# A vision kernel's beginning: image loads ahead of the weights, the sums of both first pairs together, the weights' preparation moved into and behind them

## The chip, the cores and the metric

The kernel runs on the 8 cores of one Trainium2 chip, each core with its own 16 of 128 images and without communication. The metric is the device time in microseconds of the slowest core. TensorE is the matrix engine (PE in the rows; PEld is its loading of weights), VectorE is DVE, ScalarE is ACT, GpSimd is POOL, and SyncE (SP) issues the DMAs.

## The reference

Three stages work on x of shape (128, 64, 64, 64): a tokenizer that attends inside patches of 4 x 4 pixels, a linear attention over tokens, and a feed-forward stage with causal attention and experts. Only the tokenizer matters here:

```python
x = features.reshape(b, c, h, 4, w, 4)
reduce_feats = x.mean((3, 5))...                 # one token for each patch
q = _ln(reduce_feats, ln_q_w, ln_q_b) @ Wq.T
kv = _ln(unf, ln_kv_w, ln_kv_b) @ Wkv.T          # unf: the 16 pixels of each patch
attn = softmax(q * scale . k);  aggre = attn . v
return reduce_feats + aggre @ proj_w.T + proj_b
```

## The kernel before

Images go through the tokenizer in pairs: 8 pairs for each core, two images side by side in 128 partitions, 4,096 pixels along the free axis. `X[t]` holds a pair's pixels (five buffers, named a_early and a_x in the rows). A pair is worked on in 8 chunks of 512 pixels. Each engine has a program of its own, written as a generator; a step(t) has 8 places p = 0 to 7, and what stands at a place is fixed by hand. Engines meet by counting semaphores, and each engine does its instructions in the order in which they are written.

For a pair t the query chain is: VectorE (for the first two pairs, `first_sums`, four quarters each) or GpSimd (later pairs) sums the pixels of each patch; `q_mean` (TensorE) averages over channels; `q_centre` (VectorE) subtracts; `q_squares` (ScalarE, a_csq) squares; `q_var` (TensorE); `q_log`, `q_rsd` (ScalarE); `q_norm` (GpSimd, a_xn); `q_affine` (ScalarE, a_xa); `q_project` (TensorE); `q_copy` (ScalarE, a_q). Beside it the pixels' variances: `mean_statistics` on X, `squares` on ScalarE in four quarters (into the single tile XSQ, a_early in the rows), `square_statistics` on XSQ, `copy_squares` (ScalarE, a_var), `variance` on GpSimd. In step(t), `keys_values` makes a chunk of keys at each place, and `products` on VectorE multiplies it with the query. For pair t+1 the places hold: p = 0 squares 0; p = 1 q_mean, squares 1 and 2; p = 2 q_centre, q_squares; p = 3 q_var, q_log; p = 4 mean_statistics; p = 5 squares 3; p = 6 square_statistics; p = 7 q_project, copy_squares.

XSQ ties pairs together: before its first quarter of pair t, ScalarE waits for the statistics of pair t-1:

```python
            elif h == 0:
                x_wait(act, t)
                wait(act, "stats_ready", t)
```

Ahead of step 0 stands a beginning. The tokenizer's weights (`wpack`, a_wsb, 258.5 KB) and constants (`cpack`, a_csb, 192 KB up to "spread") are folded: VectorE multiplies weights, two matmuls (L506, L507) and ScalarE copies make w_key, w_value and v_bias, and a third matmul (L510) with a last ScalarE instruction makes the projection's bias. The weights of the next phase (`linear_attention_weights`: bw_wsb 384 KB, bw_csb 128.5 KB) are prepared in between, by generators `prepare` on four engines: two small matmuls (L800, L802), two ScalarE copies into w_raw (L792, L793), a matmul (L806), its copy w_mid (L796), and VectorE's bw_ operations around them.

Of the kernel before, what the change touches and what calls it, by code (L numbers as in the profile page):

```python
# [104 lines left out]
def tokenize_phase(nc, functions, ctx, sem, S, banks, early_tiles, x, wpack, cpack, h1):  # L105
# [106 lines left out]
        return PROD[:, 512 * (c0 % PRODUCTS):512 * (c0 % PRODUCTS) + 512]  # L212

    def sync(sp, load_next):
        sp.dma_start(wsb[:], wpack).then_inc(S["consts_loaded"], 16)
        sp.dma_start(csb[:, 0:A_C["spread"]], cpack[:, 0:A_C["spread"]]).then_inc(S["consts_loaded"], 16)
        load_next(sp)

        def load(t):

            wait(sp, "v_ready", CHUNKS * (t - BUFFERS + 1))
            sp.dma_start(X[t % BUFFERS][:], x_view[t]).then_inc(x_loaded[t % BUFFERS], 16)

# [113 lines left out]

    def scalar(act, prepare_next):
        functions.load(Functions.LOGARITHM_EXPONENTIAL)
        act.wait_ge(S["consts_loaded"], 32)  # L340
        act.wait_ge(S["prep_pool"], 3)
        act.wait_ge(S["prep_pe"], 1)
        for i in (0, 64):
            nc.scalar.activation(w_key[i:i + 64, i:i + 64], pM[i:i + 64, 0:64], ACT.Copy).then_inc(S["prep_act"], 1)
            nc.scalar.activation(w_value[i:i + 64, 64 - i:128 - i], pM[i:i + 64, 64:128], ACT.Copy).then_inc(S["prep_act"], 1)
        act.wait_ge(S["prep_pe"], 2)
        nc.scalar.activation(v_bias[:], pB0[:, 0:1], ACT.Copy).then_inc(S["prep_act"], 1)
        act.wait_ge(S["prep_pe"], 3)
        act.wait_ge(S["prep_dve"], 4)
        nc.scalar.activation(proj_bias16[:], pB0[:, 2:3], ACT.Identity, bias=proj_b16[:]).then_inc(S["prep_act"], 1)  # L350
        act.wait_ge(S["prep_act"], 6)
        prepare = prepare_next(act)

        def squares(t, h):
# [92 lines left out]
        for h in range(4):  # L447
            squares(0, h)
        q_squares(0)
        next(prepare)  # L450
        q_log(0)
        q_rsd(0)
        next(prepare, None)
        q_affine(0)
        mean_squares(0)
        q_copy(0)
        copy_squares(0)

        def step(t):
            for p in range(CHUNKS):  # L460
                tv, j = value_turn(t, p)
                if p % 2 == 0 and has(tv):
                    copy_weights(tv, j)
                    copy_weights(tv, j + 1)
                if p == 0 and has(t - 3):
                    h1_copy(t - 3)
                if p == 0 and has(t + 1):
                    squares(t + 1, 0)
                if p == 1 and has(t + 1):
                    squares(t + 1, 1)  # L470
# [12 lines left out]
                if p == 4:  # L483
                    if has(t + 1):
                        q_rsd(t + 1)
                    if has(t):
                        pixel_rstd(t)
                if p == 5 and has(t + 1):
                    squares(t + 1, 3)
                    mean_squares(t + 1)  # L490
                if p == 6 and has(t + 1):
                    q_affine(t + 1)
                if p == 7 and has(t + 1):
                    copy_squares(t + 1)
                    q_copy(t + 1)
                yield
# [5 lines left out]

    def tensor(pe, prepare_next):
        pe.wait_ge(S["consts_loaded"], 32)
        pe.wait_ge(S["prep_dve"], 1)
        nc.tensor.matmul(pM[:, 0:128], c("centre", 128), kv_fold[:], start=True, stop=True).then_inc(S["prep_pe"], 1)  # L506
        nc.tensor.matmul(pB0[:, 0:1], w("wv_swapped", 128), w("lnkv_b", 1), start=True, stop=True).then_inc(S["prep_pe"], 1)  # L507
        pe.wait_ge(S["prep_act"], 5)
        pe.wait_ge(S["prep_dve"], 4)
        nc.tensor.matmul(pB0[:, 2:3], proj16[:], v_bias[:], start=True, stop=True).then_inc(S["prep_pe"], 1)  # L510
        pe.wait_ge(S["prep_act"], 6)
        prepare = prepare_next(pe)

        def by_halves(dst, weights, moving, halves):
# [103 lines left out]
            by_halves(pM[:, 256:512], proj16[:], AG[t % 2][:], SWAPPED).then_inc(S["pj_mm"], 1)  # L618

        q_mean(0)  # L620
        next(prepare)
        q_var(0)
        next(prepare)
        mean_statistics(0)
        square_statistics(0)
        q_project(0)
        next(prepare, None)

        def step(t):
# [25 lines left out]
        project(PAIRS - 1)  # L655

    def vector(dve, prepare_next):
        dve.wait_ge(S["consts_loaded"], 32)
        nc.vector.tensor_scalar(kv_fold[:], w("wkv", 128), w("lnkv_w", 1), None, ALU.mult).then_inc(S["prep_dve"], 1)
        nc.vector.tensor_scalar(lnq_w16[:], w("lnq_w", 1), 1.0 / 16, None, ALU.mult).then_inc(S["prep_dve"], 1)  # L660
        nc.vector.tensor_scalar(proj16[:], w("proj", 128), 16.0, None, ALU.mult).then_inc(S["prep_dve"], 1)
        nc.vector.tensor_scalar(proj_b16[:], w("proj_b", 1), 16.0, None, ALU.mult).then_inc(S["prep_dve"], 1)
        prepare = prepare_next(dve)

        def q_centre(t):
# [59 lines left out]

        for k in range(4):
            first_sums(0, k)
        q_centre(0)
        next(prepare)
        first_sums(1, 0)  # L730
        first_sums(1, 1)
        next(prepare, None)
        first_sums(1, 2)
        first_sums(1, 3)

        def step(t):
            for p in range(CHUNKS):
# [23 lines left out]
def linear_attention_weights(nc, sem, banks, tile, wpack, cpack):  # L761
# [18 lines left out]
    bias = tile("bias", [128, 256])  # L780
    b_mean = tile("b_mean", [128, 2])
    w_out16 = tile("w_out16", [128, 64])
    pQ = banks[0:3]
    S = {n: sem("b_" + n) for n in "consts_loaded prep_pe prep_act prep_dve".split()}

    def sync(sp):
# [2 lines left out]

    def scalar(act):  # L790
        act.wait_ge(S["prep_pe"], 1)
        nc.scalar.activation(w_raw[:, 192:256], pQ[0][:, 0:64], ACT.Copy).then_inc(S["prep_act"], 1)  # L792
        nc.scalar.activation(w_raw[:, 0:192], w("wqkv", 192), ACT.Copy).then_inc(S["prep_act"], 1)  # L793
        yield
        act.wait_ge(S["prep_pe"], 2)
        nc.scalar.activation(w_mid, pQ[1][:, 0:256], ACT.Copy, scale=1.0 / 16).then_inc(S["prep_act"], 1)  # L796

    def tensor(pe):
        pe.wait_ge(S["consts_loaded"], 32)
        nc.tensor.matmul(pQ[0][:, 0:64], wsb[0:64, B_W["wv_t"]:B_W["wv_t"] + 128], wsb[0:64, B_W["w_out"]:B_W["w_out"] + 64],  # L800
                         start=True, stop=True)
        nc.tensor.matmul(pQ[2][:, 0:64], wsb[0:64, B_W["bv_rep"]:B_W["bv_rep"] + 128], wsb[0:64, B_W["w_out"]:B_W["w_out"] + 64],  # L802
                         start=True, stop=True).then_inc(S["prep_pe"], 1)
        yield
        pe.wait_ge(S["prep_act"], 2)
        nc.tensor.matmul(pQ[1][:, 0:256], c("centre", 128), w_raw, start=True, stop=True).then_inc(S["prep_pe"], 1)  # L806
        yield
        pe.wait_ge(S["prep_dve"], 8)

    def vector(dve):  # L810
# [7 lines left out]
                                       ALU.mult, ALU.add).then_inc(S["prep_dve"], 1)  # L818
        nc.vector.tensor_copy(bias[:, 128:192], wsb[:, B_W["bias"] + 128:B_W["bias"] + 192]).then_inc(S["prep_dve"], 1)
        dve.wait_ge(S["prep_pe"], 1)  # L820
        nc.vector.tensor_tensor(bias[:, 192:256], pQ[2][:, 0:64], w("b_out", 64), ALU.add).then_inc(S["prep_dve"], 1)

        yield
        dve.wait_ge(S["prep_act"], 3)
# [1847 lines left out]
```

## Time and profile before

| what | value |
| --- | --- |
| median of 3 runs | 539.82 us (539.59 to 540.14) |
| the profiled execution | 538.87 us |
| its span, slowest core (core 0) | 536.5 us |
| spans of cores 0 to 7 | 536.5, 529.1, 535.9, 535.8, 536.3, 529.8, 536.3, 535.3 us |
| TensorE busy | 465.3 us (87%) |
| VectorE busy | 370.2 us (69%) |
| ScalarE busy | 298.6 us (56%) |
| GpSimd busy | 286.0 us (53%) |
| first matmul of the queries' chain | 16.37 us |
| end of the tokenizer's last output projection (core 0) | about 201 us |

All times in rows are from the start of the core's span. The time of the execution is larger than the span by what lies around it, 2.4 us. Engine names as above; L517 is line 517 of the program, and several uses of one helper share a line (L517 is every matmul by halves).

### The profile page before, as it was taken

The numbers are of one execution on the slowest core, as the hardware profiler recorded it, in microseconds if no ns is written. First come the engines' busy times: TensorE is split into PE (matmuls) and PEld (weight loads), VectorE is DVE, ScalarE is ACT, GpSimd is POOL, SyncE is SP. The second block draws the span as 40 slices with busy tenths as digits, with TensorE's granted clock in tenths as the row PEclk, the third lists the DMA queues.
The fourth block names the chain that finished last, engine by engine and source line by source line (L and its number), as shares of the span: only waits on it lengthen the run. The fifth ranks groups of instructions, "written<-read, shape, count | busy, mean of one in ns | idle before, by whom it ended". The sixth has DMA issues, their size and how long they took to land. (4 is left out here: it accounts for less than half of the span.)

```text
span 536.5 us, 11558 instructions; the slowest of 8 cores (529.1 to 536.5 us)
## 1 busy us (share of the span) xinstructions
PE 465.3 (87%) x4197; PEld 283.1 (53%) x4204; DVE 370.2 (69%) x712; ACT 298.6 (56%) x706; POOL 286.0 (53%) x264
## 2 busy tenths in 40 slices
PE   1799999999998977488998999998678799999997
PEld 1354555555553436357877788787423244444443
DVE  2635889988989894869795876976475654544453
ACT  3476676766844653635785596686552533444442
POOL 0058797788522433565454463756391744466650
PEclk9999999999999995759998999999888999999999
DMA  8980041240000006401120030159004255656600
GB/s 231 341 305 2 2 159 60 100 159 1 2 2 2 1 1 165 157 1 40 43 79 2 12 70 2 41 125 179 4 0 90 42 113 130 140 116 147 131 20 21
DMA packets 18951, 43.41 MB, mean 81 GB/s; under 512 B 6992, under 2 KB 7248, under 8 KB 17872
## 3 DMA queue, kind: packets, MB, share of 16 engines
q1 hardware_dynamic: 18896, 42.68, 30.4%
q8 instruction: 34, 0.56, 0.4%
q14 instruction: 21, 0.17, 0.1%
HBM read 37.30 MB, written 1.18 MB: 72 GB/s over the span
## 5 line engine op out<-in xcount | busy, mean ns | idle before, releaser
L2312 PE MATMUL bank<-h,d_wsb 64*128 64x512 f32 x176 | 89.4, 635 | 10.3 <-DVE d_hidden L2370 7.5
L2267 ACT ACTIVATE d_silu<-bank 128x512 f32<-128x512 f32 x88 | 52.3, 597 | 78.4 <-PE bank L2313 73.8
L1450 POOL TENSOR_TENSOR c_pr<-c_pr,c_rsum 128x512 f32<-128x512 f32 x48 | 50.3, 1049 | 55.5 <-DVE c_rsum L1908 55.2
L1563 ACT ACTIVATE c_pr<-bank,c_mx 128x128 f32<-128x128 f32 (+1 forms) x128 | 52.4, 429 | 34.8 <-DVE c_mx L1901 34.6
L2313 PE MATMUL bank<-d_gate_slots,d_wsb 64*128 64x512 f32 x128 | 66.1, 636 | 0.0
L2370 DVE TENSOR_TENSOR d_more_hidden<-d_silu,bank 128x512 f32<-128x512 f32 x56 | 38.4, 685 | 37.5 <-ACT d_silu L2267 37.3
L678 DVE TENSOR_TENSOR a_prod<-bank,a_q 128x512 f32<-128x512 f32 x64 | 43.9, 686 | 24.9 <-PE bank L589 24.2
L2312 PEld LDWEIGHTS bank<-h,d_wsb 64*128 64x128 f32 x176 | 30.1, 191 | 44.9 <-issue 17.8
L437 ACT ACTIVATE a_wbc<-bank 128x512 f32<-128x512 f32 x64 | 34.6, 594 | 33.5 <-PE bank L611 33.3
L2236 POOL TENSOR_TENSOR d_more_hidden<-d_more_hidden,d_gate_slots 128x512 f32<-128x512 f32 x18 | 22.7, 1272 | 46.6 <-DVE d_more_hidden L2370 46.5
L2245 POOL TENSOR_TENSOR d_gate_slots<-h,d_gate_slots 128x512 f32<-128x512 f32 x32 | 41.3, 1301 | 7.6 <-DMA d_gate_slots<-gate_lines 7.6
L686 DVE TENSOR_TENSOR a_vw<-bank,a_wbc 128x512 f32<-128x512 f32 x64 | 43.3, 676 | 1.9 <-issue 0.5
L1901 DVE TENSOR_REDUCE c_mx<-bank 128x2 f32<-128x512 f32 (+1 forms) x48 | 32.5, 681 | 17.0 <-PE bank L1677 13.6
L694 DVE TENSOR_REDUCE a_ag<-a_vw 128x32 f32<-128x512 f32 x64 | 43.1, 675 | 0.0
L2370 DVE TENSOR_TENSOR d_hidden<-d_silu,bank 128x512 f32<-128x512 f32 x32 | 21.9, 686 | 28.8 <-ACT d_silu L2267 28.8
L611 PE MATMUL bank<-a_wt,a_csb 64*64 64x512 f32 x256 | 40.6, 598 | 0.0
L1691 PE MATMUL bank<-c_csb,c_pr 128*128 128x128 f32 x192 | 30.2, 281 | 11.4 <-ACT c_pts L1571 4.6
L1677 PEld LDWEIGHTS bank<-c_kr,c_qh 128*128 128x128 f32 x256 | 31.1, 192 | 6.1 <-issue 6.0
L589 PE MATMUL bank<-a_x,a_w_key 64*64 64x256 f32 x256 | 32.1, 379 | 2.4 <-DVE a_vw L686 2.3
L593 PE MATMUL bank<-a_x,a_w_value 64*64 64x256 f32 x256 | 32.4, 382 | 1.9 <-DVE a_vw L686 1.9
L1677 PE MATMUL bank<-c_kr,c_qh 128*128 128x128 f32 x256 | 33.8, 275 | 0.0
L593 PE MATMUL bank<-a_early,a_w_value 64*64 64x256 f32 x256 | 32.6, 382 | 0.0
(241 smaller groups left out, 1141.1 us busy)
## 6 DMA issues: line engine op xcount, KB each, us to landing
a_x<-in_x SPq DMA_DIRECT2D x4, 2048.0 KB, 12.9
d_gate_slots<-gate_lines SPq DMA_DIRECT2D x16, 512.0 KB, 8.3
a_early<-in_x SPq DMA_DIRECT2D x3, 2048.0 KB, 27.2
d_gate_slots<-gate_lines SPq DMA_DIRECT2D x16, 252.0 KB
a_early<-in_x SPq DMA_DIRECT2D x4, 512.0 KB, 9.4
c_qh<-in_cc SPq DMA_DIRECT2D x4, 512.0 KB, 10.5
c_qh<-c_qc SPq DMA_DIRECT2D x16, 128.0 KB, 2.3
h<-c_ft SPq DMA_DIRECT2D x16, 128.0 KB, 2.4
```

Of the source, the lines that this page charges most:

```text
L593: last_v = nc.tensor.matmul(pV[j % 2][out_rows, o], w_value[rows, out_rows], patch_row(X[tv % BUFFERS][rows], 2 * g + r), start=True, stop ...
L678: nc.vector.tensor_tensor(by_patch(products_of(CHUNKS * t + p)), by_patch(pK[p % 2][:]), over_pixels(Q[t % 2][:, 32 * p:32 * p + 32]), ALU ...
L686: nc.vector.tensor_tensor(VW[j % 2][:], pV[j % 2][:], WBC[j % 4][:], ALU.mult).then_inc(S["vw_ready"], 1)
L694: nc.vector.tensor_reduce(AG[t % 2][:, 32 * g:32 * g + 32], by_patch(VW[j % 2][:]), AX.X, ALU.add).then_inc(S["ag_ready"], 1)
L1450: nc.gpsimd.tensor_tensor(p, p, each(RSUM[n % 4][:, 0:segments], 512 // segments), ALU.mult).then_inc(S["probs_ready"], 1)
L1563: last = nc.scalar.activation(PR[n % 4][:, o], pS[n % 3][:, o], ACT.Exp, bias=MX[n % 3][:, b:b + 1], accum_out=SUM[n % 4][:, b:b + 1])
L1677: last = nc.tensor.matmul(pS[n % 3][:, m:m + 128], q[:, i, o + 128:o + 256], k[i][:, o + 128 * kb:o + 128 * kb + 128], start=False, stop=( ...
L2245: nc.gpsimd.tensor_tensor(gates, F2[u][:], gates, ALU.mult).then_inc(S["xg_ready"], 1)
L2267: nc.scalar.activation(SG[k][:], pH1[own(t, n)][:], ACT.Silu).then_inc(S["silu_ready"], 1)
L2312: nc.tensor.matmul(pH1[own(t, n)][:], wsb[gate_rows, cols], F2[u][gate_rows, :], start=True, stop=True)
L2313: last = nc.tensor.matmul(third(t, n)[:], wsb[up_rows, cols], gated[up_rows, :], start=True, stop=True)
L2370: nc.vector.tensor_tensor(HG[(UNITS * t + n) % RING][:], SG[g % 2][:], third(t, n)[:], ALU.mult).then_inc(S["hh_ready"], 1)
```

## The change

SyncE issues X[0]'s four quarters first, then the tokenizer's weights and constants, X[1], the next phase's weights and constants, and the rest. VectorE sums pair 0 first, folds weights, centres, sums all four quarters of pair 1, and only then prepares the next phase's weights. TensorE starts with q_mean(0), folds behind it (into bank pV[0] instead of pM), and folds the bias behind mean_statistics(0). square_statistics(0) and copy_squares(0) move from the beginning into step 0 at p = 1, as does the second part of the next phase's preparation; its third part on TensorE moves to p = 5. The next phase's preparation uses other banks.

```diff
     def sync(sp, load_next):
-        sp.dma_start(wsb[:], wpack).then_inc(S["consts_loaded"], 16)
-        sp.dma_start(csb[:, 0:A_C["spread"]], cpack[:, 0:A_C["spread"]]).then_inc(S["consts_loaded"], 16)
-        load_next(sp)
...
         for k in range(4):
             rows = slice(k * PIX // 4, (k + 1) * PIX // 4)
             sp.dma_start(X[0][:, rows], x_view[0][:, rows]).then_inc(first_rows_loaded[k], 16)
+        sp.dma_start(wsb[:], wpack).then_inc(S["consts_loaded"], 16)
+        sp.dma_start(csb[:, 0:A_C["spread"]], cpack[:, 0:A_C["spread"]]).then_inc(S["consts_loaded"], 16)
         load(1)
+        load_next(sp)
...
     def scalar(act, prepare_next):
+        def fold_weights():   # waits for consts, prep_pool 3, prep_pe 1; four copies, prep_pe 2; v_bias
...
+        def fold_bias():      # waits prep_pe 3, prep_dve 4; proj_bias16
...
         q_squares(0)
-        next(prepare)
+        fold_weights()
         q_log(0)
         q_rsd(0)
-        next(prepare, None)
         q_affine(0)
+        fold_bias()
         mean_squares(0)
         q_copy(0)
-        copy_squares(0)
+        next(prepare)
...
                 if p == 0 and has(t + 1):
                     squares(t + 1, 0)
+                if t == 0 and p == 1:
+                    next(prepare, None)
+                    copy_squares(0)
                 if p == 1 and has(t + 1):
                     squares(t + 1, 1)
                     squares(t + 1, 2)
...
     def tensor(pe, prepare_next):
         q_mean(0)
+        fold_weights()
+        q_var(0)
+        mean_statistics(0)
+        fold_bias()
         next(prepare)
-        q_var(0)
-        next(prepare)
-        mean_statistics(0)
-        square_statistics(0)
         q_project(0)
-        next(prepare, None)
...
                     keys_values(t, p)
+                if t == 0 and p == 1:
+                    square_statistics(0)
+                if t == 0 and p in (0, 5):
+                    next(prepare, None)
...
     def vector(dve, prepare_next):
         for k in range(4):
             first_sums(0, k)
+        fold_weights()
         q_centre(0)
+        for k in range(4):
+            first_sums(1, k)
         next(prepare)
-        first_sums(1, 0)
-        first_sums(1, 1)
-        next(prepare, None)
-        first_sums(1, 2)
-        first_sums(1, 3)
...
                 if has(t):
                     products(t, p)
+                if t == 0 and p == 1:
+                    next(prepare, None)
...
-    pQ = banks[0:3]
+    pRaw, pMid, pBias = banks[2][:, 0:64], banks[3][:, 0:256], banks[4][:, 64:128]
```

## Rows read from the trace of the kernel before

**Rows 1.** Timeline of core 0: start us, us, engine, line, instruction, idle before.

```profile
4.82 0.77 PE L506 MATMUL bank<-a_kv_fold,a_csb 128*128 128x128 f32 x2 [4.82 <-DVE a_lnq_w L660]
...
7.26 0.26 ACT L350 ACTIVATE a_proj_bias<-bank,a_proj_b 128x1 f32<-128x1 f32 x1 [0.68 <-PE bank L510]
...
13.49 1.22 DVE L722 TENSOR_REDUCE a_sum<-a_early 128x64 f32<-128x1024 f32 x1 [0.38 <-DMA a_early<-in_x]
...
16.37 1.12 PE L517 MATMUL bank<-a_sum,a_csb 64*64 64x256 f32 x4 [9.15 <-DVE a_sum L722]
...
17.42 0.68 PE L800 MATMUL bank<-bw_wsb 64*128 64x64 f32 x2
...
17.90 0.63 PE L802 MATMUL bank<-bw_wsb 64*128 64x64 f32 x2
...
18.69 0.35 ACT L793 ACTIVATE bw_w_raw<-bw_wsb 128x192 f32<-128x192 f32 x1
...
19.51 1.22 PE L806 MATMUL bank<-bw_w_raw,bw_csb 128*128 128x256 f32 x2
...
20.66 5.61 PE L545 MATMUL bank<-a_early,a_csb 128*32 128x256 f32 x64
...
21.04 2.35 DVE L722 TENSOR_REDUCE a_sum<-a_x 128x64 f32<-128x1024 f32 x2 [2.24 <-DMA a_x<-in_x]
...
21.39 0.60 ACT L401 ACTIVATE a_xa<-a_xn,a_wsb,a_lnq_w 128x256 f32<-128x256 f32 x1 [0.25 <-POOL a_xn L279]
21.51 0.20 PEld L545 LDWEIGHTS bank<-a_early,a_csb 128*32 128x32 f32 x4 [0.23 <-issue]
...
26.19 0.20 PEld L517 LDWEIGHTS bank<-a_xa,a_wsb 64*64 64x64 f32 x4 [0.41 <-issue]
...
26.46 1.65 PEld L589 LDWEIGHTS bank<-a_early,a_w_key 64*64 64x64 f32 x16
...
26.89 0.38 ACT L407 ACTIVATE a_q<-bank 128x256 f32<-128x256 f32 x1 [1.92 <-PE bank L517]
27.17 0.59 ACT L419 ACTIVATE a_var<-bank 128x512 f32<-128x512 f32 x1
27.65 2.95 ACT L361 ACTIVATE a_early<-a_x 128x1024 f32<-128x1024 f32 x3
...
28.19 0.35 PEld L517 LDWEIGHTS bank<-a_sum,a_csb 64*64 64x64 f32 x4
...
29.91 0.69 DVE L678 TENSOR_TENSOR a_prod<-bank,a_q 128x512 f32<-128x512 f32 x1 [0.60 <-PE bank L589]
30.52 0.41 DVE L670 TENSOR_TENSOR a_cen<-a_sum,bank 128x256 f32<-128x256 f32 x1
...
30.96 0.42 ACT L366 ACTIVATE a_csq<-a_cen 128x256 f32<-128x256 f32 x1 [0.37 <-DVE a_cen L670]
...
36.62 1.93 PE L545 MATMUL bank<-a_early,a_csb 128*32 128x256 f32 x32
```

**Rows 2.** Timeline of core 0: q_var(1) and the last output projection.

```profile
31.43 0.19 PEld L517 LDWEIGHTS bank<-a_csq,a_csb 64*64 64x64 f32 x4 [1.16 <-ACT a_csq L366]
...
200.85 0.19 PEld L517 LDWEIGHTS bank<-a_ag,a_proj 64*64 64x64 f32 x4 [2.59 <-DVE a_ag L694]
```

**Rows 3.** Timeline of core 7, the same two instructions.

```profile
30.53 0.20 PEld L517 LDWEIGHTS bank<-a_csq,a_csb 64*64 64x64 f32 x4 [1.16 <-ACT a_csq L366]
...
199.95 0.29 PEld L517 LDWEIGHTS bank<-a_ag,a_proj 64*64 64x64 f32 x4 [2.59 <-DVE a_ag L694]
```

**Rows 4.** Timeline of core 6: third quarter's sum, first sum of pair 1.

```profile
15.06 2.46 DVE L722 TENSOR_REDUCE a_sum<-a_early 128x64 f32<-128x1024 f32 x2 [0.74 <-DMA a_early<-in_x]
...
22.29 2.35 DVE L722 TENSOR_REDUCE a_sum<-a_x 128x64 f32<-128x1024 f32 x2 [2.19 <-DMA a_x<-in_x]
```

**Rows 5.** Busy by stretch, core 6; granted clock, DMA share, GB/s last.

```profile
2.00:10.00 8.00, 1.57 (x6) 1.43 (x6) 0.55 (x4) 1.11 (x7) 0.00 (x0) 1.00 0.90 231
10.00:18.00 8.00, 0.34 (x2) 0.32 (x4) 4.88 (x4) 4.23 (x4) 0.00 (x0) 1.00 1.03 339
```

More of the change, by code:

```diff
@@ L339, in scalar @@
         functions.load(Functions.LOGARITHM_EXPONENTIAL)
[L340 to L351, printed above, removed]
+        def fold_weights():
+            act.wait_ge(S["consts_loaded"], 32)
+            act.wait_ge(S["prep_pool"], 3)
+            act.wait_ge(S["prep_pe"], 1)
+            for i in (0, 64):
+                nc.scalar.activation(w_key[i:i + 64, i:i + 64], pV[0][i:i + 64, 0:64], ACT.Copy).then_inc(S["prep_act"], 1)
+                nc.scalar.activation(w_value[i:i + 64, 64 - i:128 - i], pV[0][i:i + 64, 64:128], ACT.Copy).then_inc(S["prep_act"], 1)
+            act.wait_ge(S["prep_pe"], 2)
+            nc.scalar.activation(v_bias[:], pB0[:, 0:1], ACT.Copy).then_inc(S["prep_act"], 1)
+        def fold_bias():
+            act.wait_ge(S["prep_pe"], 3)
+            act.wait_ge(S["prep_dve"], 4)
+            nc.scalar.activation(proj_bias16[:], pB0[:, 2:3], ACT.Identity, bias=proj_b16[:]).then_inc(S["prep_act"], 1)
+            act.wait_ge(S["prep_act"], 6)
         prepare = prepare_next(act)
@@ L504, in tensor, with fold_weights, fold_bias @@
         pe.wait_ge(S["consts_loaded"], 32)
[L505 to L511, printed above, removed]
+        def fold_weights():
+            pe.wait_ge(S["prep_dve"], 1)
+            nc.tensor.matmul(pV[0][:, 0:128], c("centre", 128), kv_fold[:], start=True, stop=True).then_inc(S["prep_pe"], 1)
+            nc.tensor.matmul(pB0[:, 0:1], w("wv_swapped", 128), w("lnkv_b", 1), start=True, stop=True).then_inc(S["prep_pe"], 1)
+        def fold_bias():
+            pe.wait_ge(S["prep_act"], 5)
+            pe.wait_ge(S["prep_dve"], 4)
+            nc.tensor.matmul(pB0[:, 2:3], proj16[:], v_bias[:], start=True, stop=True).then_inc(S["prep_pe"], 1)
+            pe.wait_ge(S["prep_act"], 6)
         prepare = prepare_next(pe)
@@ L657, in vector, with fold_weights @@
     def vector(dve, prepare_next):
[L658 to L662, printed above, removed]
+        def fold_weights():
+            dve.wait_ge(S["consts_loaded"], 32)
+            nc.vector.tensor_scalar(kv_fold[:], w("wkv", 128), w("lnkv_w", 1), None, ALU.mult).then_inc(S["prep_dve"], 1)
+            nc.vector.tensor_scalar(lnq_w16[:], w("lnq_w", 1), 1.0 / 16, None, ALU.mult).then_inc(S["prep_dve"], 1)
+            nc.vector.tensor_scalar(proj16[:], w("proj", 128), 16.0, None, ALU.mult).then_inc(S["prep_dve"], 1)
+            nc.vector.tensor_scalar(proj_b16[:], w("proj_b", 1), 16.0, None, ALU.mult).then_inc(S["prep_dve"], 1)
         prepare = prepare_next(dve)
@@ L791, in scalar @@
         act.wait_ge(S["prep_pe"], 1)
[L792 removed]
+        nc.scalar.activation(w_raw[:, 192:256], pRaw, ACT.Copy).then_inc(S["prep_act"], 1)
         nc.scalar.activation(w_raw[:, 0:192], w("wqkv", 192), ACT.Copy).then_inc(S["prep_act"], 1)
@@ L795, in scalar @@
         act.wait_ge(S["prep_pe"], 2)
-        nc.scalar.activation(w_mid, pQ[1][:, 0:256], ACT.Copy, scale=1.0 / 16).then_inc(S["prep_act"], 1)
+        nc.scalar.activation(w_mid, pMid, ACT.Copy, scale=1.0 / 16).then_inc(S["prep_act"], 1)
     def tensor(pe):
         pe.wait_ge(S["consts_loaded"], 32)
-        nc.tensor.matmul(pQ[0][:, 0:64], wsb[0:64, B_W["wv_t"]:B_W["wv_t"] + 128], wsb[0:64, B_W["w_out"]:B_W["w_out"] + 64],
+        nc.tensor.matmul(pRaw, wsb[0:64, B_W["wv_t"]:B_W["wv_t"] + 128], wsb[0:64, B_W["w_out"]:B_W["w_out"] + 64],
                          start=True, stop=True)
-        nc.tensor.matmul(pQ[2][:, 0:64], wsb[0:64, B_W["bv_rep"]:B_W["bv_rep"] + 128], wsb[0:64, B_W["w_out"]:B_W["w_out"] + 64],
+        nc.tensor.matmul(pBias, wsb[0:64, B_W["bv_rep"]:B_W["bv_rep"] + 128], wsb[0:64, B_W["w_out"]:B_W["w_out"] + 64],
                          start=True, stop=True).then_inc(S["prep_pe"], 1)
@@ L805, in tensor @@
         pe.wait_ge(S["prep_act"], 2)
-        nc.tensor.matmul(pQ[1][:, 0:256], c("centre", 128), w_raw, start=True, stop=True).then_inc(S["prep_pe"], 1)
+        nc.tensor.matmul(pMid, c("centre", 128), w_raw, start=True, stop=True).then_inc(S["prep_pe"], 1)
         yield
@@ L820, in vector @@
         dve.wait_ge(S["prep_pe"], 1)
-        nc.vector.tensor_tensor(bias[:, 192:256], pQ[2][:, 0:64], w("b_out", 64), ALU.add).then_inc(S["prep_dve"], 1)
+        nc.vector.tensor_tensor(bias[:, 192:256], pBias, w("b_out", 64), ALU.add).then_inc(S["prep_dve"], 1)
         yield
```

## The prediction, made before the changed kernel was run

> **What bounds the kernel now.** I read the timeline of the first 32 us first, since the change lives there. The reader is to see two chains. One is the query chain of pair 0: quarters of the first images land, VectorE sums them, TensorE averages the sums (first matmuls at 16.37), ScalarE and GpSimd make the normalised query, and the query projection q_project(0) starts at 26.19 [rows 1]. It waits in TensorE's order behind 64 statistics matmuls that take 5.61 us. The other chain is step 0 itself: from q_project(0) at 26.19 to q_var(1), the weight load at 31.43 that waits for a_csq (ScalarE's squares of pair 1's centred sums), are 5.24 us [rows 1, 2].
>
> Then I asked whether a shift there reaches the end of the stage. Core 0 has q_var(1) at 31.43 and its last output projection at 200.85; core 7 has them at 30.53 and 199.95 [rows 2, 3]. Both distances are 169.42 us: a start 0.90 us earlier is 0.90 us earlier at the end of the tokenizer. Nothing between waits for anything outside this chain, so **the start time of q_var(1) is the number to forecast**, and the change to the program is its shift. After the tokenizer every phase follows by semaphores, and I add nothing there.
>
> Last came the loads. X[1] (pair 1) lands at 21.04 on core 0, 22.29 on core 6 [rows 1, 4]. Before 10 us core 6's queue moves 231 GB/s, after it 339 [rows 5]. The loads are in one queue, so I count bytes in issue order.
>
> **The change part by part.**
>
> *Order of loads.* Before, the four weight and constant loads (wa 265, ca 197, wb 393, cb 132 thousand bytes, 986 together) go ahead of the four quarters of X[0] (524 each) and X[1] (2,097). After: four quarters, wa, ca, X[1], wb, cb. Two sums coincide. Ahead of and with ca there are now 4 x 524 + 461 = 2,558; before, 986 + 3 x 524 = 2,559 were ahead of and with the third quarter, which landed at 13.49 on core 0 and 15.06 on core 6 [rows 1, 4]. So the constants land then, not at 4.4. And through cb there are 5,180, as there were through X[1]: the weights of the next phase (wb, cb) land where X[1] did, 21.04 on core 0 and 22.29 on core 6. The last quarter has 461 less ahead than the constants, 1.4 us at 339 GB/s [rows 5]; its sum of 1.22 us ends with them. The sums no longer set the beginning; the constants do.
>
> *TensorE's chain from the constants (core 0).* q_mean(0) 1.12; then the two folding matmuls, 0.77 for the row at 4.82 and 0.2 that I allow for the second of one column [rows 1]; the centring and its squares (0.42 each) lie beside them; q_var(0) 1.12 like q_mean; the 32 statistics matmuls on X, at four in 0.43 as in the row at 21.51, 3.43; fold_bias, the row at 7.26 with 0.68 of waiting and 0.26 of work, 0.94 [rows 1]. That is 7.59, and with handoffs of about 0.05 each 7.7. From 13.49 it gives 21.2; the weights of the next phase land at 21.04. Then its two small matmuls run, 17.42 to 18.53 before, 1.11 [rows 1]. So q_project(0) starts at 22.3, 3.9 us earlier than 26.19. ScalarE's five folding copies lie beside q_var(0); GpSimd's normalisation and the affine step were ready 4.2 before q_project took them (a_xa ends at 21.99 [rows 1]); they move with q_var(0), 2.8 earlier, and wait still. VectorE: X[1] has 525 fewer bytes ahead and lands 1.5 us earlier, its four sums (2.35 for two) end near 24.3, so products(0,0) start near 25.3; that lies beside TensorE's work, as nothing waits for them before keys(0,3).
>
> *What has been put into step 0.* keys(0,0) starts 0.27 after q_project and a chunk of keys takes 0.87 (26.46 to 28.19 for two) [rows 1]. Behind keys(0,0) now stands the matmul for w_mid. It waits for ScalarE's two copies, which follow q_copy(0): 0.70 from q_project to q_copy, then 0.28, 0.2 and 0.35, so it starts 1.5 after q_project (0.36 of waiting). It took 1.22 at the slow spacing [rows 1]; the statistics fall from 5.61/2 and 3.43 to 1.93 once the spacing is short [rows 1], so I take half, 0.61. Then keys(0,1) 0.87 and the square statistics of pair 0, 1.93. Their end is 1.5 + 0.61 + 0.87 + 1.93 = 4.91 after q_project.
>
> Here is the wait that decides. XSQ is one tile, and squares(1,0) waits for stats_ready of pair 0. Before, the statistics were done ahead of q_project and this wait was free. Now ScalarE stands until 4.91, and behind it are w_mid's copy, copy_squares(0), squares(1,1) and (1,2), and q_squares(1). From the rows: 0.08 handoff, 0.95 a square (2.95 for three), 0.35 w_mid (a copy like q_copy's 0.38), 0.48 copy_squares (27.17 to 27.65), 2.0 for two squares, 0.42 q_squares and 0.08 handoffs: 4.36 [rows 1]. VectorE's branch from w_mid's end (three small operations, each under a_cen's 0.41; products(0,2) 0.69; q_centre 0.41 [rows 1]) is below 2.33 and hides behind copy_squares and the two squares, 2.48. q_var(1) starts 4.91 + 4.36 = 9.27 after q_project, against 5.24: **growth 4.03**. q_log(1), GpSimd's normalisation and its sums of pair 2 are queued behind that.
>
> *Sum.* Core 0: -3.9 + 4.03 = +0.13, q_var(1) at 31.57. But the time is that of the slowest core. Core 6 also is among the long ones. Its constants land at 15.06, so TensorE's chain ends at 22.8 (its weights are there at 22.29), q_project at 23.9, q_var(1) at 33.1 [rows 4]. Two credits for it. (a) The slow beginning: 231 against 339 GB/s over 8 us is 2.5 us lost [rows 5]. Whether this follows the small loads, which now come mid-stream, or the first microseconds, no row tells; bounds 0 and 2.5. X[0]'s own quarters moved in that stretch too, so I am nearer to nothing and take 0.7. (b) TensorE's short spacing: on core 0 the slow spacing still stood at 21.51, over 5 us after the first matmul at 16.37, and now TensorE's first matmul comes 2.9 us sooner. The granted clock reads 1.00 all the time [rows 5], so the spacing is what shows the level here. Bounds 0 and 1.5 (all of the statistics at 1.93 instead of 3.43); I take 0.3, as most of the 7 us of work still come before. So 33.1 - 1.0 = 32.1 on the latest core, against 31.43 before: **+0.7**.
>
> The profiled execution took 538.87 with a span of 536.5, 2.4 around it that stay; it would be 539.6. It is 0.95 below the median of 539.82, so the median becomes **540.5**.
>
> *A rule that bears on credit (a).* The Trainium skill, in "DMA: Bandwidth & Descriptors", section "Bandwidth", advises to batch transfers to 1 MiB or more for three quarters of peak, and says that small transfers are dominated by descriptors. By that rule the four loads of 0.13 to 0.39 MB in front are what made the start slow, and moving them would recover most of the 2.5; the sum would then be near -1.1. The trace shows the slow stretch but not its cause.
>
> **The rivals.**
>
> *A. The loads stream at the later rate from the start (faster).* For: 231 against 339 GB/s, and small loads at the front. Against: the quarters themselves are in it. Price on core 6: 2.5 off the chain, and with the short spacing for part of the statistics another 0.8: 33.1 - 3.3 = 29.8, but the weights of the next phase then land at 19.8, 0.3 behind the chain, and hold it: 30.1. -1.3: 538.5. It decides from a recovery of 2.8 us in all over the uncredited chain. The rule above is this rival's.
>
> *B. No credit (slower).* The constants land by byte count on every core, and the spacing stays long until then: 33.1, +1.7, 541.5. For: it needs nothing new, only [rows 4]. If the spacing is still long during q_project, keys and w_mid's matmul (0.5 + 0.9 + 0.6), 543. It is slower by over 0.2% once the credits are below 0.6.
>
> *C. The squares' wait is covered.* If q_var(1) were set by TensorE alone, the growth would be 1.93 + 0.61 + 0.36 = 2.9 and the result -0.3: no difference. Against: the wait stands in the code in front of five ScalarE instructions; nothing lets ScalarE pass it.
>
> **How the numbers follow.** 0.2%, about what a measurement of this kernel can tell from no change, is 1.08 us. My case (+0.7 and its neighbours from -1.0 to +1.05, C among them) 0.50; A 0.15; B 0.35, since the credits must reach 0.6 and neither is shown. That gives faster 0.15, same 0.50, slower 0.35. The range for 8 in 10 reaches from 538.4 to 542.2: it takes in A's mild half and B without its long spacing; the case's own is 538.8 to 540.9.
>
> **What the profile after would show.** Constants landing at 13 to 15 us (the first fold on VectorE then); q_project(0) at 22 to 23.5; ScalarE idle for about 3 us before squares(1,0), released by TensorE's statistics; w_mid's matmul between keys(0,0) and keys(0,1); q_var(1) about 9.3 after q_project(0); and from q_var(1) to the last output projection again about 169.4. The prediction is wrong if the constants land by 12 on the slow cores, if the slow spacing reaches into step 0, or if the later phases take the shift otherwise than one to one.

## The result and the profile after

The changed kernel takes 542.78 us in the median (541.52 to 543.58, 6 runs) against 540.0 us for the kernel before on the same chips: ratio 1.0046, 95% interval 1.0032 to 1.006. It is slower by 0.46%; the forecast was 540.5 with a range to 542.2, and 0.35 for slower. The profiled execution took 542.81 us. Some executions are slower, mostly by some per cent, while a die shows a lower granted clock; the ratios and intervals here leave these out, the medians don't.

The timeline of core 3, the slowest of that execution (start, length, engine and line, operation, idle before):

```profile
12.13 1.22 DVE L738 TENSOR_REDUCE a_sum<-a_early 128x64 f32<-128x1024 f32 x1 [0.92 <-DMA a_early<-in_x]
...
14.04 1.12 PE L528 MATMUL bank<-a_sum,a_csb 64*64 64x256 f32 x4 [14.04 <-DMA a_csb<-in_ca]
...
17.18 3.64 PE L556 MATMUL bank<-a_early,a_csb 128*32 128x256 f32 x32
...
20.75 0.59 PE L520 MATMUL bank<-a_v_bias,a_proj 128*128 128x1 f32 x2
20.99 4.60 DVE L738 TENSOR_REDUCE a_sum<-a_x 128x64 f32<-128x1024 f32 x4 [5.36 <-DMA a_x<-in_x]
...
23.82 0.65 PE L816 MATMUL bank<-bw_wsb 64*128 64x64 f32 x2 [2.48 <-DMA bw_csb<-in_cb]
...
24.83 0.29 PEld L528 LDWEIGHTS bank<-a_xa,a_wsb 64*64 64x64 f32 x4
24.83 1.12 PE L528 MATMUL bank<-a_xa,a_wsb 64*64 64x256 f32 x4
...
25.74 1.92 PE L600 MATMUL bank<-a_early,a_w_key 64*64 64x256 f32 x8
...
27.59 1.08 PE L822 MATMUL bank<-bw_w_raw,bw_csb 128*128 128x256 f32 x2
...
29.61 1.93 PE L556 MATMUL bank<-a_early,a_csb 128*32 128x256 f32 x32
...
31.67 1.06 ACT L364 ACTIVATE a_early<-a_x 128x1024 f32<-128x1024 f32 x1 [4.93 <-PE bank L556]
...
35.73 0.19 PEld L528 LDWEIGHTS bank<-a_csq,a_csb 64*64 64x64 f32 x4 [2.34 <-ACT a_csq L369]
...
205.14 0.19 PEld L528 LDWEIGHTS bank<-a_ag,a_proj 64*64 64x64 f32 x4 [2.59 <-DVE a_ag L710]
```

The constants, not the sums, release the first matmul (14.04, where rows 1 had 16.37 after a_sum). q_project(0) starts at 24.83, 1.36 earlier than the 26.19 of core 0 in [rows 1]. Then everything given back is in view: TensorE stands 2.48 us for the next phase's weights (23.82); q_project takes 1.12 where 0.65 is the short form; a chunk of keys takes 1.92; ScalarE waits 4.93 us before squares(1,0) for the statistics; q_var(1) comes at 35.73, 4.30 later than in [rows 2]. From there to the last output projection are 169.41 us, as in [rows 2, 3].

Core 5 of the same execution, with the same order of work, had a short wait:

```profile
14.11 0.29 PEld L528 LDWEIGHTS bank<-a_sum,a_csb 64*64 64x64 f32 x4 [14.11 <-DMA a_csb<-in_ca]
...
21.82 0.40 PE L816 MATMUL bank<-bw_wsb 64*128 64x64 f32 x2 [0.42 <-ACT a_proj_bias L352]
...
22.38 0.20 PEld L528 LDWEIGHTS bank<-a_xa,a_wsb 64*64 64x64 f32 x4
22.38 0.65 PE L528 MATMUL bank<-a_xa,a_wsb 64*64 64x256 f32 x4
...
23.88 0.70 PE L822 MATMUL bank<-bw_w_raw,bw_csb 128*128 128x256 f32 x2
...
25.52 1.93 PE L556 MATMUL bank<-a_early,a_csb 128*32 128x256 f32 x32
...
31.64 0.19 PEld L528 LDWEIGHTS bank<-a_csq,a_csb 64*64 64x64 f32 x4 [2.34 <-ACT a_csq L369]
```

Here the distance from q_project(0) to q_var(1) is 9.26 us; 9.27 was forecast. The same two starts on all cores of the changed kernel, with TensorE's wait ahead of the next phase's small matmuls and, before that wait, the length of its bias matmul (0.38 at the short spacing, 0.59 at the long one, between them where the level changed):

| core | bias matmul | wait | q_project(0) | its form | q_var(1) | distance |
| --- | --- | --- | --- | --- | --- | --- |
| 0 | 0.38 | 1.86 | 23.34 | 1.12 | 34.04 | 10.70 |
| 1 | 0.59 | 0.64 | 22.69 | 1.12 | 34.50 | 11.81 |
| 2 | 0.42 | 0.91 | 22.65 | 0.65 | 31.91 | 9.26 |
| 3 | 0.59 | 2.48 | 24.83 | 1.12 | 35.73 | 10.90 |
| 4 | 0.59 | 1.24 | 23.39 | 1.12 | 34.88 | 11.49 |
| 5 | 0.59 | 0.42 | 22.38 | 0.65 | 31.64 | 9.26 |
| 6 | 0.38 | 2.48 | 23.38 | 1.12 | 35.05 | 11.67 |
| 7 | 0.38 | 2.34 | 22.94 | 1.12 | 34.71 | 11.77 |

Before, the distance was 5.24 or 5.25 on seven cores and 5.31 on one, always with the short form.

The six slow cores are of two kinds. On cores 0, 6 and 7 the bias matmul was short, so the clock had risen, and the granted clock shows that it fell again. This is core 6, the granted clock being the third number from the end of a line (TensorE was last busy ahead of the wait at 19.9 and went on at 22.37):

```profile
18.00:20.00 2.00, 1.89 (x30) 0.86 (x22) 0.00 (x0) 0.72 (x3) 0.77 (x1) 1.00 0.81 275
22.00:28.00 6.00, 5.63 (x22) 3.17 (x24) 5.00 (x10) 0.75 (x3) 0.00 (x0) 0.50 0.98 340
30.00:32.00 2.00, 2.00 (x29) 1.09 (x22) 0.00 (x0) 1.01 (x2) 0.00 (x0) 1.00 1.01 336
```

On cores 1, 3 and 4 the bias matmul was still long (0.59): no short matmul stands ahead of the wait, so nothing shows that their clock had risen, and their matmuls turn short only at w_mid's or behind it. Their granted clock reads 1.00 all the while, so no fall is recorded. Core 3, the slowest of all, is one of them:

```profile
22.00:28.00 6.00, 4.18 (x17) 2.56 (x18) 4.71 (x10) 1.01 (x4) 0.00 (x0) 1.00 1.01 345
```

Core 6's stretches (busy times, then granted clock, DMA share, GB/s), which answer to [rows 5]:

```profile
2.00:10.00 8.00, 0.00 (x0) 0.00 (x0) 2.65 (x3) 2.34 (x4) 0.00 (x0) 1.00 0.97 248
10.00:18.00 8.00, 4.13 (x24) 2.07 (x28) 3.19 (x7) 3.94 (x10) 0.00 (x0) 1.00 1.05 319
```

The start moved 248 GB/s instead of 231 and the next stretch 319 instead of 339; in the mean of the eight cores it is 254 instead of 238 and then 320 instead of 346. With the images in front the start is still the slow stretch, and what it gained, the next one gave back.

### The profile page after: what moved, and what is told of

It is laid out like the page before. It is cut to its first block and busy times, and to the rows that moved or that the text cites. A ratio compares the mean times of both kernels' runs of the same rounds, so it can differ in the third digit from the quotient of the medians.

```text
span 540.7 us, 11567 instructions; the slowest of 8 cores (530.7 to 540.7 us)
## 1 busy us (share of the span) xinstructions
PE 467.3 (86%) x4204; PEld 282.9 (52%) x4204; DVE 370.4 (69%) x712; ACT 298.4 (55%) x706; POOL 286.1 (53%) x264
## 5 line engine op out<-in xcount | busy, mean ns | idle before, releaser
L2328 PE MATMUL bank<-h,d_wsb 64*128 64x512 f32 x176 | 90.7, 645 | 9.5 <-DVE d_hidden L2386 7.2
L2261 POOL TENSOR_TENSOR d_gate_slots<-h,d_gate_slots 128x512 f32<-128x512 f32 x32 | 41.3, 1300 | 10.8 <-DMA d_gate_slots<-gate_lines 10.8
L1707 PE MATMUL bank<-c_csb,c_pr 128*128 128x128 f32 x192 | 30.3, 281 | 11.4 <-ACT c_pts L1587 4.6
L600 PE MATMUL bank<-a_early,a_w_key 64*64 64x256 f32 x256 | 32.8, 386 | 0.0
```

What stands on the lines that cost most here:

```text
L600: last_k = nc.tensor.matmul(pK[p % 2][out_rows, o], w_key[rows, out_rows], patch_row(X[t % BUFFERS][rows], 2 * p + r), start=True, stop=True)
L2261: nc.gpsimd.tensor_tensor(gates, F2[u][:], gates, ALU.mult).then_inc(S["xg_ready"], 1)
L2328: nc.tensor.matmul(pH1[own(t, n)][:], wsb[gate_rows, cols], F2[u][gate_rows, :], start=True, stop=True)
```

## The experiments

**Theory 1:** TensorE's wait for the next phase's weights lets its clock fall back or keeps it from rising, and the slow matmuls behind it, up to the statistics, cost 1.4 to 2.6 us. **Theory 2:** the single tile of squares makes ScalarE wait for statistics that now stand behind the query projection, which costs more than TensorE's own 1.9 us. **Rivals:** the clock was low because it had not yet risen; only TensorE's work counts; X[1]'s landing is the limit. In all runs the time is that of the slowest core, and the phases after the tokenizer take 328 to 337 us from core to core in every kernel, so that one execution's core times carry more noise than the distances. Distances and starts are of the profiled execution of each run.

**1. Filling the wait.**

```diff
         fold_bias()
+        for _ in range(3):
+            nc.tensor.matmul(pM[:, 0:256], c("centre", 128), X[0][:, 0:256], start=True, stop=True)
         next(prepare)
         q_project(0)
```

> The changed kernel with three more matmuls of 256 columns (results unused) on TensorE where it waits for the next phase's weights. Theory 1 (TensorE's idle wait of 1 to 2.5 us lets its clock fall, and the slow matmuls that follow add 1.5 to 2.5 us on six of eight cores): the distance from q_project(0) to q_var(1) is 9.3 on nearly all cores instead of 10.7 to 11.8, q_var(1) lies at 32 to 33.5, time 540.5 to 541.5 (the filling itself can push q_project(0) by up to 1 us). Rival (the slow matmuls have nothing to do with the wait; the cost is only the order in step 0): the distance stays at 10.7 to 11.8 and the time rises to 543 to 544.

Measured: 542.25 us, ratio 1.0045 (1.0032 to 1.0059). The distance is 9.26 on all eight cores. Core 6's timeline:

```profile
19.51 0.38 PE L520 MATMUL bank<-a_v_bias,a_proj 128*128 128x1 f32 x2
...
22.37 0.66 PE L816 MATMUL bank<-bw_wsb 64*128 64x64 f32 x2 [2.48 <-DMA bw_csb<-in_cb]
...
26.14 1.22 PE L822 MATMUL bank<-bw_w_raw,bw_csb 128*128 128x256 f32 x2
```

is that of the changed kernel, and this is the filled one:

```profile
21.79 1.56 PE L637 MATMUL bank<-a_early,a_csb 128*128 128x256 f32 x6 [0.35 <-ACT a_proj_bias L352]
23.29 0.43 PE L818 MATMUL bank<-bw_wsb 64*128 64x64 f32 x2
...
23.87 0.65 PE L528 MATMUL bank<-a_xa,a_wsb 64*64 64x256 f32 x4
...
25.37 0.70 PE L824 MATMUL bank<-bw_w_raw,bw_csb 128*128 128x256 f32 x2
```

In the changed kernel the matmul for the bias was already short (0.38 at 19.51), and after 2.48 us of waiting the same kind of small matmul, and w_mid's, are long again. With the wait filled they are short. The granted clock reads 1.00 from 10 to 32 us on all eight cores, where the changed kernel has 0.92, 0.84 and 0.84 on cores 0, 6 and 7. The filling helps both kinds of core: on cores 1 and 2 the bias matmul was still long (0.59) and the filling itself ran long (2.93), yet q_project took 0.65. The time fell by less than forecast, as the filling itself pushed q_project(0) to 25.0 and 25.4 on two cores, so that q_var(1) still lies at 34.66 on the latest.

**2. The next phase's weights ahead of X[1].**

```diff
-        load(1)
-        load_next(sp)
+        load_next(sp)
+        load(1)
```

> The changed kernel with the next phase's weights issued ahead of X[1] instead of behind it. Theory 1: they land near 15, TensorE does not wait for them, q_project(0) stands at 22.5 to 23.2 on all cores, the distance to q_var(1) is 9.3, q_var(1) at 32 to 32.5, time 540.3 to 541. X[1] lands 1.5 us later and is hidden. Rival (X[1]'s landing is what counts, VectorE's sums of pair 1 are the limit): q_var(1) no earlier than 34, time 542.5 or more.

Measured: 540.54 us, ratio 1.0009 (1.0 to 1.0018), as theory 1 had it. The short form is there on seven of eight cores, the distance 9.26 on three and 10.2 to 10.6 on four, where q_mean(1) waited for the sums of the later X[1]. So the rival of X[1]'s landing has a part here. Core 3 is the exception: the long form, distance 11.93, without a wait above 0.5 us from 13.13 to 33. The clock can also be late in rising without a wait, so the wait is not the only way to the long form.

**3. The square statistics ahead of the query projection again.**

```diff
         fold_bias()
+        square_statistics(0)
         next(prepare)
         q_project(0)
...
-                if t == 0 and p == 1:
-                    square_statistics(0)
```

with copy_squares(0) back behind mean_squares(0).

> The changed kernel with the square statistics of pair 0 and copy_squares(0) back ahead of the query projection; all else as changed. Theory 2 (the single tile of squares makes ScalarE wait for these statistics, which costs 2.4 us beyond TensorE's own 1.9): the distance from q_project(0) to q_var(1) falls from 9.3 to 6.2, the statistics fill TensorE's wait for weights so its clock stays, q_project(0) at 23 to 25, q_var(1) at 29.5 to 31, time 538 to 539.5. Rival (only TensorE's work counts, not ScalarE's wait): the distance is 7.3 and the time 540.2 or more.

Measured: 539.26 us, ratio 0.9987 (0.9976 to 0.9999). The distance is 6.15 to 6.17 on all cores, the short form on all, q_var(1) at 29.1 to 30.3. Core 0:

```profile
20.40 0.43 PE L520 MATMUL bank<-a_v_bias,a_proj 128*128 128x1 f32 x2
21.18 1.93 PE L556 MATMUL bank<-a_early,a_csb 128*32 128x256 f32 x32 [0.35 <-ACT a_proj_bias L352]
23.05 0.43 PE L815 MATMUL bank<-bw_wsb 64*128 64x64 f32 x2
...
23.63 0.65 PE L528 MATMUL bank<-a_xa,a_wsb 64*64 64x256 f32 x4
...
29.79 0.65 PE L528 MATMUL bank<-a_csq,a_csb 64*64 64x256 f32 x4 [0.79 <-ACT a_csq L369]
```

The statistics lie in what was the wait; by the waits of the table (1.93 less 0.42 to 2.48) they cost the projection an estimated 0 to 1.5 us. 9.26 - 6.16 = 3.1 us of the distance belonged to the two moves together: 1.93 is TensorE's work, and 1.2 is what ScalarE's chain behind it cost. That rest is not the wait alone, as this run also takes copy_squares(0), 0.59 of ScalarE's time, out of step 0.

**4. Tiles of their own for pair 0's squares.**

```diff
-                wait(act, "stats_ready", t)
+                wait(act, "stats_ready", t if t > 1 else 0)
...
-            nc.scalar.activation(XSQ[:, a], X[t % BUFFERS][:, a], ACT.Square)
+            nc.scalar.activation(FIRST_XSQ[h] if t == 0 else XSQ[:, a], X[t % BUFFERS][:, a], ACT.Square)
```

> The changed kernel with pair 0's squares in tiles of their own, so that squares(1,0) need not wait for the statistics; order unchanged. Theory 2: ScalarE's chain behind the statistics is 1.3 us shorter (one square and w_mid's copy leave it), so the distance from q_project(0) to q_var(1) is 8.0 on cores with fast matmuls and about 10 on the others; time 541.2 to 541.7 against 542.8 of the changed kernel. Rival (this wait is not on the path): no difference, 542.8.

Measured: 542.85 us, ratio 1.0057 (1.0044 to 1.007). The distance is 8.15 or 8.16 (counted as before from q_project's weight load, 22.6 to 30.76 on core 2) on three cores: 1.1 us less than 9.26, the wait is real. But on the other five it was 9.45 to 10.8, with slow matmuls; on these five the granted clock fell to between 0.50 and 0.53 in the stretch from 24 to 26 us, on the other three it reads 1.00. The latest q_var(1) lay at 34.35, 1.4 us earlier than in the changed kernel, but the time is the same, 542.85, and missed the forecast of 541.2 to 541.7: on that core the later phases took 337.2 us, against 335.6 on core 3 of the changed kernel. So the distance shows ScalarE's wait, and the time does not.

**5. The next phase's preparation taken out of the beginning** (changed kernel otherwise; its parts now at p = 3, 4, 5 of step 0 and p = 1, 3, 5 of step 1).

```diff
-        next(prepare)
         q_project(0)
...
+                if (t, p) in ((0, 3), (1, 1), (1, 5)):
+                    next(prepare, None)
```

> The changed kernel with the preparation of the next phase's weights taken out of the beginning on all engines and put into steps 0 and 1 (its matmuls at p = 3 of step 0 and p = 1 of step 1, where TensorE had idle time). Nothing on TensorE waits for those weights any more before step 0. Theory 1: q_project(0) at 21 to 21.7, distance to q_var(1) 8.3 on cores with fast matmuls, q_var(1) at 29.5 to 30, time 538 to 539; where the clock has still not risen by itself, 2 us more. Rival (the clock stays slow in step 0 whether or not TensorE waits): distance 10 or more on most cores, time 540 to 541.

Measured: 539.23 us, ratio 0.9973 (0.9961 to 0.9984). Distance 8.15 or 8.16 on seven cores; one core stayed slow (9.86) though it waited for nothing. q_project(0) at 20.4 to 21.7. No wait for the next phase's weights, and 3.5 us less than the changed kernel; the time is still 0.2 us above the forecast of 538 to 539.

**6. Both repairs (3 and 5).**

> The changed kernel with both: the square statistics of pair 0 ahead of the query projection, and the next phase's preparation in steps 0 and 1. Theories 1 and 2 together: q_project(0) at 23.2 to 24.5, distance back at about 5.3, q_var(1) at 28.5 to 29.8, time 537.3 to 538.5, the image loads' earlier start shows at last. If VectorE's sums of pair 1 (X[1] lands near 20.5, sums end near 25.3) limit instead, q_mean(1) follows them and q_var(1) is 3.2 behind: 28.5 at the least.

Measured: 537.86 us, ratio 0.995 (0.9936 to 0.9965). The distance is 5.24 to 6.17, q_var(1) at 28.1 to 29.2: q_mean(1), at 24.9 to 25.9, now follows VectorE's sums of X[1] on six cores.

**7. The kernel before, loads as they were, with only the preparation moved into the steps.**

> The kernel before, loads in their old order, with only the next phase's preparation taken out of the beginning into steps 0 and 1. TensorE's beginning loses 2.3 us of slow matmuls, but X[1] lands at 21 to 22.3 and VectorE's sums end at 25.7 to 27, q_mean(1) follows: q_var(1) at 29.2 to 30.3 against 30.5 to 31.4; time 538.7 to 539.3. If the early matmuls were needed to raise TensorE's clock, the distances grow and the time is 540 or more.

Measured: 539.88 us, ratio 0.9993 (0.9984 to 1.0002): no gain, the forecast of 538.7 to 539.3 missed. q_project(0) lay at 25.0 to 27.4, no earlier than before. On core 0 the 64 statistics matmuls began at 21.24 and took 5.78, though no small matmul stood behind q_mean(0) any more:

```profile
21.24 0.20 PEld L545 LDWEIGHTS bank<-a_early,a_csb 128*32 128x32 f32 x8 [0.76 <-issue]
...
21.24 5.78 PE L545 MATMUL bank<-a_early,a_csb 128*32 128x256 f32 x64
```

The small matmuls were not free, but they were not wasted either. Without them TensorE comes from q_mean(0) to the first statistics in 3.13 us instead of 4.29 on every core, but the 64 statistics matmuls then take 5.53 us in the mean of the cores instead of 4.60: the spacing turns short later. That leaves 0.2 us, and q_mean(0) itself came at 17.6 in the mean instead of 17.0, as the images landed later in this execution. The placement in the steps costs 0.55: from q_var(1) to the last projection 169.97 instead of 169.42 on most cores.

**8. As 7, and the next phase's weights issued behind X[1]** (the tokenizer's own weights still first).

```diff
-        load_next(sp)
...
         load(1)
+        load_next(sp)
```

> As the previous run, and the next phase's weights issued behind X[1]: the tokenizer's own small weights still come first, folded in the idle beginning. X[0] and X[1] land 1.5 us earlier. Theory: q_mean(0) at 15 to 16, q_project(0) at 22.5 to 23.5, distance 5.3, limited by X[1]'s sums to q_var(1) at 28.5 to 29; time 537 to 538, at least as fast as with the images first. Rival (the images must be first of all to gain): no faster than the previous run, 538.7 or more.

Measured: 537.69 us, ratio 0.9951 (0.9935 to 0.9966), distance 5.24 on all eight cores, q_var(1) at 28.05 to 29.21. Against 7 this is the load order alone: 2.2 us. The images did not have to go first of all: 0.5 MB out of their way was enough to do as well as run 6 (537.86).

**9. The changed kernel with early work on TensorE.**

```diff
     def tensor(pe, prepare_next):
+        pe.wait_ge(first_rows_loaded[0], 16)
+        for _ in range(8):
+            nc.tensor.matmul(pM[:, 0:256], X[0][:, 0:128], X[0][:, 0:256], start=True, stop=True)
         pe.wait_ge(S["consts_loaded"], 32)
```

> The changed kernel with eight more matmuls of 256 columns (results unused) on TensorE as soon as the first quarter of X[0] has landed, so that its clock can rise before the real work. Theory 1 (the wait for the next phase's weights is what makes step 0 slow): the statistics before the wait run at the short spacing (1.9 instead of 3.6 us) and TensorE reaches the wait at 18.5 to 19.5, stands there 2.5 to 4 us until 22 or later, and the matmuls behind it are slow again on most cores: distance 10.5 or more, q_var(1) at 33 to 35, time 541.5 to 543. Rival (the clock is slow in step 0 because it had not risen by then): with the early work it is fast, distance 9.3 on all cores, q_var(1) at 31.5 to 33, time 540 to 541.

Measured: 542.25 us, ratio 1.0037 (1.0024 to 1.0051). Core 0:

```profile
16.58 1.93 PE L559 MATMUL bank<-a_early,a_csb 128*32 128x256 f32 x32
18.45 0.38 PE L523 MATMUL bank<-a_v_bias,a_proj 128*128 128x1 f32 x2
22.10 0.66 PE L819 MATMUL bank<-bw_wsb 64*128 64x64 f32 x2 [3.27 <-DMA bw_csb<-in_cb]
...
23.11 1.12 PE L531 MATMUL bank<-a_xa,a_wsb 64*64 64x256 f32 x4
24.02 1.92 PE L603 MATMUL bank<-a_early,a_w_key 64*64 64x256 f32 x8
25.86 1.22 PE L825 MATMUL bank<-bw_w_raw,bw_csb 128*128 128x256 f32 x2
```

and the granted clock of the same core from 22 to 28 us:

```profile
22.00:28.00 6.00, 5.90 (x24) 3.25 (x26) 4.72 (x9) 0.75 (x3) 0.00 (x0) 0.50 1.00 348
```

Here a clock that had risen is seen to fall. The statistics run at their short 1.93, TensorE then stands 3.27 us, and every matmul up to w_mid's is long again. In the stretch from 24 to 26 us the granted clock is 0.50 on all eight cores, after waits of 1.24 to 4.07 us. On cores 1, 2 and 5 it had fallen once before (0.50 from 14 to 18 us): they stood 2.8 to 3.1 us between the early matmuls and the constants, and q_mean(0) took the long 1.12. The distance is 10.8 to 11.9 on all eight cores, where the changed kernel had 9.26 on two: reaching the wait sooner made it longer. So the rival, a clock that had only not yet risen, does not hold for this run, nor for cores 0, 6 and 7 of the changed kernel; for its cores 1, 3 and 4 nothing excludes it.

**10. As 8, with ten early matmuls on TensorE while it waits for the first images.**

> The kernel before with the next phase's preparation in steps 0 and 1 and its weights issued behind X[1] (as in the eighth run), and ten matmuls of 256 columns (results unused) on TensorE while it waits for the first images. The chain from q_mean(0) to q_project(0) then runs at the short spacing: 2 to 2.5 us less, q_project(0) at 20.5 to 21.5. But q_mean(1) has to wait for VectorE's sums of X[1], which end at 24 to 25.5 in any case: q_var(1) only 0.3 to 0.8 earlier, 27.8 to 28.8, time 537.0 to 537.7 against 537.7. If the work between is too sparse to hold the clock, no difference.

Measured: 537.91 us, ratio 0.9965 (0.9947 to 0.9982). q_project(0) came at 19.9 to 21.4, but q_mean(1) only at 24.1 to 25.5: X[1] is the limit, as forecast, and there is no gain over 8. The time is 0.2 us above the forecast of 537.0 to 537.7. On cores 5 and 7 the sixteen records of keys behind q_mean(1) took 3.35 and 3.46 instead of 1.94, after waits of 1.99 and 1.81 us for the sums of X[1], and core 5 has q_var(1) at 30.16; core 4 kept the short form after 1.83.

**11. As 6, with the eight early matmuls.**

> The changed kernel with both repairs (statistics of squares ahead of the projection, next phase's preparation in steps 0 and 1), and the eight early matmuls. TensorE has no long wait from the constants on, so the clock stays high: chain from constants to q_project(0) 2.5 to 3 us shorter, q_project(0) at 19.5 to 20.5; then q_mean(1) waits for VectorE's sums of X[1] (24.9 to 25.6 in the run without the early matmuls), so q_var(1) stays at 28.1 to 28.9 and the time at 537.5 to 538: the second image pair has become the limit. If the time falls below 537, it was not.

Measured: 539.9 us, ratio 0.9985 (0.9958 to 1.0013): the forecast of 537.5 to 538 missed, with executions between 536.64 and 542.34. On core 2:

```profile
20.80 1.89 PE L602 MATMUL bank<-a_early,a_w_key 64*64 64x256 f32 x16
25.10 0.97 PE L530 MATMUL bank<-a_sum,a_csb 64*64 64x256 f32 x4 [2.41 <-DVE a_sum L738]
25.85 3.31 PE L602 MATMUL bank<-a_early,a_w_key 64*64 64x256 f32 x16
```

Sixteen records of keys took 1.89 before a wait of 2.41 us and 3.31 after it. The wait had only changed its place and its releaser: the sums of X[1]. But core 4 of the same execution stood as long and stayed short:

```profile
25.17 0.65 PE L530 MATMUL bank<-a_sum,a_csb 64*64 64x256 f32 x4 [2.54 <-DVE a_sum L738]
25.77 1.94 PE L602 MATMUL bank<-a_early,a_w_key 64*64 64x256 f32 x16
```

Core 6 is slow for another wait, 4.03 us for the constants: its granted clock is 0.50 from 16 to 24 us, both groups of statistics take 3.64, and q_var(1) comes at 30.02. A wait of about 2 us thus costs the short spacing on some cores and not on others, and the traces do not show what decides.

## Why the prediction was wrong, step by step

*Loads and constants: right.* The first matmul came at 13.44 to 14.42 against 13.49 to 15.06 by byte count less 0.7 of credit (a).

*The wait for the next phase's weights, put at nothing: wrong on the slowest core.* The weights were taken to land where X[1] had, at 22.29 at the latest and not behind TensorE's chain. On core 3 the chain had ended at 21.63 (ScalarE's bias instruction, begun at 21.37), but the weights released TensorE only at 23.82. So q_project(0) came at 24.83 instead of 22.9 (23.9 less the credits of 1.0).

*TensorE's chain: right.* On core 5 it took 8.27 from the first matmul to q_project(0) (14.11 to 22.38), against 7.7 + 1.11 = 8.8 at the long spacing throughout.

*Growth of step 0: right in size where the matmuls are short.* 9.26 against 9.27, made of the statistics and ScalarE's wait; runs 3 and 4 take the two apart. Rival C, in which ScalarE's wait would not count, fell: runs 3 and 4, and the 4.93 us of idle ahead of squares(1,0).

*The step that failed is credit (b), TensorE's spacing.* The prediction gave the earlier start of work 0.3 us back, on the ground that the clock would rise sooner, and took short matmuls for step 0. It had no wait between fold_bias and the next phase's small matmuls, so it did not ask what a wait there does to the clock. In its place, the long spacing stood in step 0 on six cores and cost 1.4 to 2.6 us of distance (10.70 to 11.81 against 9.26). On cores 0, 6 and 7 the clock had risen and fell back (granted clock 0.50 on core 6 from 22 to 28 us); on cores 1, 3 and 4 no short matmul came before. With work in place of the wait the distance is 9.26 on all eight cores (run 1), so the wait is what made the difference. It is not the whole cause of a late rise: without it, one core in eight was still late in each of runs 2 and 5. Run 9 has the fall on all eight cores; runs 10 and 11 have it on some and not on others.

*How the two add up.* On core 3, q_var(1) came at 35.73 instead of 32.1: 1.9 us from the later q_project(0) and 1.6 from the distance. On core 6, from which the sum was made, it came at 35.05: 0.5 and 2.4. The profiled execution missed by 3.2 us (542.81 against 539.6). The median missed by only 2.3 (542.78 against 540.5), because the prediction added 0.95 from the profiled execution to the median, as the kernel before had it, and the changed kernel's profiled execution lay at its median. That part is luck too. The tail of rival B (long spacing during q_project, keys and w_mid's matmul: 543) came near the time for a reason it did not name, and by luck: the constants landed with the credit that B denies. Three sums of the prediction are slightly off and change nothing: the chain's terms give 7.58, rival C comes to -0.4, and B's tail to 543.5.

*Rival A fell:* the early rate rose only from 231 to 248 GB/s, and the next stretch lost it again. "DMA: Bandwidth & Descriptors" of the Trainium skill, section "Bandwidth", advises 1 MiB or more for a DMA and calls transfers under 64 KB dominated by descriptors. The trace does not contradict the page: the smallest load here is 132 KB, and the quarters that now stand in front are 524 KB. But the slow start was not that of the four weight and constant loads. *The pass-through held* on every core of the changed kernel: 169.4 us. It is not exact everywhere: single cores of other executions have up to 171.5 (core 5 of run 2).

That the image loads' earlier start is worth something is so: run 8 has it, 2.2 us against run 7.

Left open is why the clock was late on single cores that did not wait (core 3 in run 2, core 4 in run 5, core 1 of the changed kernel with a wait of 0.64), why it fell after a wait of 1.36 us on core 0 of run 4 and not after 2.54 on core 4 of run 11, and how much of the slower core's time in one execution is the later phases' own spread.

## What to carry to other kernels

When work is moved in front of a load that lands later, count the matrix engine's standing still there twice: once as time, once as the slower matmuls that may follow it. They followed on six of eight cores here, and filling the wait prevented it on all. Taking small matmuls out of waits that exist anyway gains little (run 7). The work that frees a single tile takes with it, when it is moved back, the engine that waits to reuse the tile, and the price is more than its own length (here 1.93 us of TensorE, and 1.1 more by run 4). To start images sooner, it was enough to move out of their way what is needed latest (here 0.5 MB, 2.2 us).

## What the runs showed of the hardware

The same matmuls take 1.12 or 0.65, 1.22 or 0.70, 1.92 or 1.03 us for four, two and eight records. Where the granted clock of these stretches reads 0.50 (core 6 of the changed kernel from 22 to 28 us, all cores of run 9 from 24 to 26), the matmuls are long. So I take the long form for the lower of the two levels (1.2 against 2.4 GHz). A reading of 1.00 in the beginning does not prove the higher level: core 3 has it from 22 to 28 us with matmuls of 1.12 and 1.92, and so have all cores at their first matmul. There the spacing shows the level and the granted clock does not. The Trainium skill, "TensorE: Matmul & The Clock Gate", Part 1, has the low clock as the default that activity releases. Core 0 of run 9 agrees: 1.93 for the statistics, 3.27 us of standing still, then 1.12 for q_project at a granted clock of 0.50. Core 4 of run 11, short again after 2.54 us, shows that not every wait of this kind ends in the low clock.
